# Six full tiles of pair rows and a stacked remainder in the first interaction layer of a recommender kernel

## The chip, the core and the metric

The kernel runs on one core of a Trainium2 chip. The metric is the device time of one launch in microseconds (us). A core has the engines TensorE (PE, its weight loads shown apart as PEld), VectorE (DVE), ScalarE (ACT), GpSimd (POOL) and SyncE (SP, here a queue of DMA issues). Each works through its own list in order; semaphores tie the lists together.

## What is computed

1024 samples have 39 table rows of 16 numbers each. Three interaction layers of 128 outputs follow, then a small dense tower:

```python
e = jnp.stack([tbl_f[ids[:, f]] for f in range(39)], axis=1)          # (1024, 39, 16)
def _cin_layer(X0, Xi, W, b):
    Wr = W.reshape(H, F0_, Fi)
    return jnp.einsum('hjk,bjd,bkd->bhd', Wr, X0, Xi) + b[None, :, None]
...
for W, b in ((W0, b0), (W1, b1), (W2, b2)):
    Xi = _cin_layer(X0, Xi, W, b)
    res.append(Xi.sum(axis=2))
h = jnp.concatenate([z, dense_ctx], axis=1)                           # 3*128 + 16
h = jnp.maximum(h @ W_top1 + b_top1, 0.0)
h = jnp.maximum(h @ W_top2 + b_top2, 0.0)
y = h @ W_top3
```

In layer 0 both factors are X0, so the weights of the pairs (j,k) and (k,j) are added beforehand and only 39 x 20 pairs are left: row j times row j+s, for the 20 shifts s.

## The kernel before, in words

The samples go in 8 batches (`BT`, index i) of 128. A batch is 16 tiles (`TPB`, index u) of 8 samples x 16 numbers = 128 columns; four tiles make a chunk (`CHUNKS` = 32, index q, tile d in it). For every tile layer 1 fills 10 PSUM banks (`NB`, step s), each by three matmuls of 512 columns (three products of the high and low parts of weights and data, L449 to L451); one bank has 384 columns. Five banks rotate: a bank's matmuls wait until the bank five steps back was read, by ACT at the steps 1, 4, 6, 9 (`prods`, L657) and by DVE at the other six (`acc`, L795 to L800). POOL adds ACT's four products (L354), folds them (L358), adds DVE's sum (L363) and makes `x2t` (L368), which PE uses two tiles later (`gram_tile`, L460). ACT's first product of a tile may not overwrite its buffer before POOL's first add of the tile ahead.

What belongs to the next chunk q+1 is woven in at the steps at = 10 d + s of the chunk q. DVE multiplies the pairs (`pair_products`, L764): seven tiles of 3 shifts x 39 rows = 117 rows, at steps 0, 4, ..., 24. PE multiplies them by the weights as full fp32 into bank `l0` (`layer0`, L425), at steps 6, 10, ..., 30, and turns X0 by four matmuls against the identity (`transpose_x0`, L416) at step 3; ACT copies that to `e_sc` (L623). SP loads the operands two chunks ahead: the left rows once per chunk (`load_x0a`, L250), the shifted rows once per tile (`load_x0s`, L255).

The dense tower of batch i-1 runs during batch i: layer 2 at the tiles 2 to 5 (L474), `top1` at tile 6 (L484 to L487), `top2` at tile 7 (L495), `top3` at tile 8 (L502). `top1` has in each of its four groups one matmul over the 16 dense inputs (L487); `top3` has a stationary operand one column wide.

POOL also starts the table lookups of the following batches, by software DMA, three per tile (L337): 24 fields at the tiles 0 to 7 for the next batch, 15 at the tiles 11 to 15 for the one after it; at the tiles 8 to 10 there are none. The program starts with 39 of them; the stores to DRAM, the loads of chunk 0, its pair products and its layer 0 follow. Meanwhile DVE adds up the layer 0 weights (L743) and PE turns all weights (L400).

Of the kernel before, what the change touches and what calls it, by code (L numbers as in the profile page):

```python
# [4 lines left out]
F32 = mybir.dt.float32  # L5
# [42 lines left out]
S_PAIR, S_MM, EVERY = 0, 6, 4  # L48
S_X1, S_XL = 32, 34
# [39 lines left out]
def cin_tower(nc, dense_ctx, ids, tables, W_top1, b_top1, W_top2, b_top2, W_top3,  # L89
# [3 lines left out]
    with ctx:  # L93
# [67 lines left out]
        small_loaded = sem("small_loaded")  # L161
        w0_summed = sem("w0_summed")
# [10 lines left out]
        b_loaded = [sem(f"b_loaded{t}") for t in range(T0)]  # L173
        pairs_made = sem("pairs_made")
        l0_mm = sem("l0_mm")
# [50 lines left out]

        @block.sync
        def _(sp):
# [68 lines left out]
            for t in range(T0):  # L297
                load_x0s(0, t)
# [555 lines left out]
```

## Time and profile before

| | us |
|---|---|
| median of 3 runs (lowest, highest) | 1369.62 (1369.18, 1371.06) |
| the profiled execution's own time | 1370.72 |
| its span in the trace | 1369.0 |
| busy: PE, DVE, ACT, POOL | 1312.0, 1026.3, 754.8, 1078.2 |
| first matmul of layer 1 | starts at 72.88 |

The trace's span begins with the first instruction and ends with the last, so 1.7 us of the execution's time lie outside of it. A matmul's busy time overlaps with its neighbours' in the array; what one costs is the distance from start to start in a stream without gaps, or its piece in the chain of waits, which is cut without overlaps. An fp32 matmul stands as two instructions, a transpose and one of layer 1's matmuls as one.

### The profile page before, as it was taken

The page shows a single profiled execution, that of the slowest core. Times are in us where ns is not written, and L with a number is a line of the kernel's source. Part 1 is how long each engine was busy: PE and PEld are TensorE (multiplying, and loading weights), DVE is VectorE, ACT ScalarE, POOL GpSimd, SP SyncE. Part 2 cuts the span into 40 slices and gives each one's busy share as a digit, 9 for nine tenths or more (in the row PEclk, how much of TensorE's full clock was granted, in tenths as well). Part 3 has the DMA queues.
Part 4 walks back from the last instruction along what each step waited for, and adds up shares of the span by engine and source line. Part 5 has one row for each costly group of instructions (what it writes and reads, how often), then busy time and mean ns, then how long its engine had stood idle before and what let it go on. Part 6 is the DMA issues. An engine that isn't in the chain of part 4 may idle for free.

```text
span 1369.0 us, 21766 instructions
## 1 busy us (share of the span) xinstructions
PE 1312.0 (96%) x5941; PEld 1012.6 (74%) x5941; DVE 1026.3 (75%) x3271; ACT 754.8 (55%) x2590; POOL 1078.2 (79%) x1088
## 2 busy tenths in 40 slices
PE   2499999999999999999999999999999999999998
PEld 2367677877778777787777777787777877777777
DVE  2178788768887688777887688866887768876883
ACT  2156565456655566555654566645665556654672
POOL 7678888887888878888788887888788887754573
PEclk9699999999999999999999999999999999999999
DMA  9431321113111131212212131111312112111000
GB/s 267 86 112 46 60 64 44 55 38 79 52 52 46 26 84 46 67 45 40 71 32 72 48 66 57 53 41 37 79 53 67 38 30 80 36 64 50 1 1 1
DMA packets 119818, 78.26 MB, mean 57 GB/s; under 512 B 83192, under 2 KB 88832, under 8 KB 119440
## 3 DMA queue, kind: packets, MB, share of 16 engines
q1 hardware_dynamic: 109712, 74.30, 19.7%
q0 software_dynamic: 9984, 2.58, 2.1%
q8 instruction: 47, 0.77, 0.2%
q14 instruction: 75, 0.61, 0.1%
HBM read 72.97 MB, written 3.87 MB: 56 GB/s over the span
## 4 chain that ended last, share of the span: by engine, by line
PE 86%; POOL 7%; DVE 3%; issue 2%; ACT 1%; DMA 1%; SPq 0%; POOLq 0%; DVEq 0%; ACTq 0%
PE y L449 19%; PE y L451 19%; PE y L450 19%; PE l L425 13%; PE tl L474 5%; PE gr L460 5%; POOL e_land L337 5%; DVE acc L800 2%; PE gr L416 1%; POOL psum L354 1%; PE tl L495 1%; PE tl L487 1%; PE tl L484 1%; POOL total L363 1%; POOL psum L358 1%
## 5 line engine op out<-in xcount | busy, mean ns | idle before, releaser
L800 DVE SCALAR_TENSOR_TENSOR acc<-y,e_sc,acc 128x128 f32<-128x128 f32 x2688 | 739.1, 343 | 183.4 <-PE y L451 181.3
L657 ACT ACTIVATE prods<-y,e_sc 128x128 f32<-128x128 f32 x2048 | 584.7, 372 | 529.0 <-PE y L451 397.5
L449 PE MATMUL y<-w1hi,x1hi 128*128 128x512 f32 (+1 forms) x1280 | 595.0, 465 | 6.2 <-DVE acc L800 4.1
L451 PE MATMUL y<-w1hi,x1lo 128*128 128x512 f32 (+1 forms) x1280 | 494.8, 387 | 0.0
L450 PE MATMUL y<-w1lo,x1hi 128*128 128x512 f32 (+1 forms) x1280 | 494.6, 386 | 0.0
L354 POOL TENSOR_TENSOR psum<-psum,prods 128x512 f32<-128x512 f32 x256 | 348.8, 1363 | 125.3 <-ACT prods L657 100.9
L337 POOL DMA_INDIRECT e_land<-in_tbl,ids_sb x312 | 306.3, 982 | 88.7 <-issue 63.7
L449 PEld LDWEIGHTS y<-w1hi,x1hi 128*128 128x128 f32 x1280 | 241.0, 188 | 94.6 <-issue 22.0
L450 PEld LDWEIGHTS y<-w1lo,x1hi 128*128 128x128 f32 x1280 | 241.4, 189 | 76.2 <-issue 35.8
L451 PEld LDWEIGHTS y<-w1hi,x1lo 128*128 128x128 f32 x1280 | 240.2, 188 | 48.8
L425 PE MATMUL l<-pairs,w0t 117*128 117x512 f32 x448 | 230.3, 597 | 0.3 <-DVE pairs L764 0.3
L764 DVE TENSOR_TENSOR pairs<-x0a,x0s 117x512 f32<-117x512 f32 x224 | 203.5, 909 | 21.5 <-DMA x0s<-x_scratch 20.0
L354 POOL TENSOR_TENSOR psum<-prods 128x512 f32<-128x512 f32 x128 | 165.6, 1294 | 29.5 <-ACT prods L657 29.4
L363 POOL TENSOR_TENSOR total<-psum,acc 128x256 f32<-128x256 f32 x127 | 100.7, 793 | 10.0
L795 DVE SCALAR_TENSOR_TENSOR acc<-y,e_sc,b1rep 128x128 f32<-128x128 f32 x128 | 44.4, 347 | 80.2 <-POOL total L363 53.9
L358 POOL TENSOR_TENSOR psum<-psum 128x256 f32<-128x256 f32 x128 | 98.7, 771 | 4.6
L425 PEld LDWEIGHTS l<-pairs,w0t 117*128 117x128 f32 x448 | 85.2, 191 | 20.1 <-issue 3.2
L474 PEld LDWEIGHTS tl<-gram,w2T 128*128 128x128 f32 x624 | 84.2, 193 | 12.2 <-issue 5.1
L460 PE MATMUL gr<-diag,x2t 128*128 128x320 f32 x256 | 90.5, 434 | 2.0 <-ACT e_sc L623 1.7
L636 ACT ACTIVATE diag<-e_sc,mask 128x156 f32<-128x156 f32 x256 | 88.3, 434 | 0.0
L474 PE MATMUL tl<-gram,w2T 128*128 128x128 f32 x624 | 85.8, 277 | 0.0
L460 PEld LDWEIGHTS gr<-diag,x2t 128*128 128x128 f32 x256 | 47.4, 188 | 39.7 <-issue 33.8
(80 smaller groups left out, 521.3 us busy)
## 6 DMA issues: line engine op xcount, KB each, us to landing
x0s<-x_scratch SPq DMA_DIRECT2D x224, 234.0 KB
x0a<-x_scratch SPq DMA_DIRECT2D x32, 234.0 KB
e_land<-in_tbl,ids_sb POOLq DMA_INDIRECT x312, 2.4
gram<-in_L_rec_W SPq DMA_DIRECT2D x2, 2496.0 KB, 12.4
x_scratch<-e_land SPq DMA_DIRECT2D x32, 104.0 KB, 3.9
w2T<-in_L_rec_W SPq DMA_DIRECT2D x2, 760.5 KB, 7.8
wt<-in_W_top SPq DMA_DIRECT2D x1, 768.0 KB
w2T<-in_L_rec_W SPq DMA_DIRECT2D x2, 370.5 KB, 7.7
```

The source lines that it names most:

```text
L337: pool.indirect_dma_start(out=e_land[:, f, :], out_offset=None, in_=tables[f], in_offset=bass.IndirectOffsetOnAxis(ap=ids_sb[:, f:f + 1], ...
L354: pool.tensor_tensor(psum4[:, :], left, prods[:, e + 1, :], ALU.add).then_inc(prods_added, 1)
L363: pool.tensor_tensor(total[:, :], psum2[:, :], acc[:, n % 2, :, :].rearrange("p m h -> p (m h)"), ALU.add).then_inc(folded, 1)
L425: pe.matmul(l0[:, :], lhsT=w0t[:, t, :], rhs=pairs[:, m % P_SLOTS, :], start=(t == 0), stop=(t == T0 - 1)).then_inc(l0_mm, 1)
L449: pe.matmul(bank[:, 0:w], lhsT=hi, rhs=w1hi[:, cols], start=True, stop=False)
L450: pe.matmul(bank[:, 0:w], lhsT=hi, rhs=w1lo[:, cols], start=False, stop=False)
L451: pe.matmul(bank[:, 0:w], lhsT=lo, rhs=w1hi[:, cols], start=False, stop=True).then_inc(ready, 1)
L460: pe.matmul(gr[:, 0:TB * JX], lhsT=x2t[:, n % X2_SLOTS, :], rhs=diag[:, q % 2, d, :, :].rearrange("p b j -> p (b j)"), start=True, stop=Tr ...
L474: ins = pe.matmul(tl[:, 0:P], lhsT=w2T[:, j, :], rhs=gram[k % 2][:, j, :], start=(j == 0), stop=(j == F - 1))
L657: ins = act.activation(prods[:, e, j * H:(j + 1) * H], bank[:, j * H:(j + 1) * H], ACT.Copy, scale=e_sc[:, q % 2, d, k * JB + j:k * JB + j ...
L764: dve.tensor_tensor(pairs[:, m % P_SLOTS, :], x0a[:, q % 2, :], x0s[0:PR, t, :], ALU.mult)\
L800: ins = dve.scalar_tensor_tensor(a, yj, x, a, ALU.mult, ALU.add)
```

## The change

Layer 0's pairs are laid out anew. The rows 0 to 31 with 4 shifts each make five tiles of 128 rows; the rows 32 to 38 with the first 18 shifts make a sixth (126 rows and two of zeros). The last 14 pairs (7 rows, 2 shifts) are split into a high and a low part and stacked three times (high with high weights, high with low weights, low with high weights), for two chunks together, in one tile `left_hl`; it is multiplied by `w0l` in a single matmul of layer 1's kind. DVE makes the `left` products and the low part, ACT the high part (`round_left`). The operands of the sixth tile (`x0r`) and of the rest (`x0l`) have loads of their own, two and, every other chunk, twelve. X0 is turned by four PE transposes from plain rows (`x0p`), loaded for it. The dense inputs and the last layer's weights are padded with zeros to 128. The diff, cut to its core:

```diff
@@ sizes and places
-SPT = 3
-T0 = -(-SHIFTS // SPT)
-PR = SPT * F
+J_WIDE, S_WIDE, T_WIDE = 32, 4, 5
+J_REST, S_REST = F - J_WIDE, 18
+LEFT_AT = (0, 32, 64)
+LEFT_CHUNKS = 2
+T_FULL = T_WIDE + 1
+T0 = T_FULL + 1
+LEFT_LOADS = 2 * LEFT_CHUNKS * len(LEFT_AT)
+S_LEFT_PAIR, S_LEFT_HI, S_LEFT_LO = 2, 5, 9
@@ SP
+            def load_x0r(q):
+                wait(sp, pairs_made, q * T_FULL)
+                for n, step in enumerate((0, ROW)):
+                    sp.dma_start(x0r[0:J_REST * S_REST, n, :], x0_rows(J_WIDE, q, [ROW, J_REST], [step, S_REST]))\
+                        .then_inc(b_loaded[T_WIDE], 16)
+            def load_x0l(q):
+                wait(sp, left_made, q // LEFT_CHUNKS)
+                for n in range(LEFT_LOADS):
+                    sp.dma_start(*left_load(q, n)).then_inc(l_loaded, 16)
+            def load_x0p(q):
+                if q:
+                    sp.wait_ge(gr_ready, esc_use(q - 1) + 1)
+                sp.dma_start(x0p[0:F, :], x0_rows(0, q, [ROW, F])).then_inc(p_loaded, 16)
...
+                sp.wait_ge(zeros_done, 6)
@@ PE
-                pe.wait_ge(a_loaded[q % 2], 16 * (q // 2 + 1))
+                pe.wait_ge(p_loaded, 16 * (q + 1))
                 for d in range(TPC):
-                    ins = pe.matmul(gr[:, d * F:(d + 1) * F], lhsT=x0a[:, q % 2, d * P:(d + 1) * P],
-                                    rhs=ident[0:PR, 0:SPT * (F - 1) + 1:SPT], start=True, stop=True)
+                    ins = pe.transpose(gr[:, d * P:(d + 1) * P], x0p[:, d * P:(d + 1) * P], ident[:, :])
...
+                else:
+                    u, c = divmod(q, LEFT_CHUNKS)
+                    pe.wait_ge(left_lo, u + 1)
+                    pe.matmul(l0[:, :], lhsT=w0l[:, c, :], rhs=left_hl[:, :], start=False, stop=True).then_inc(l0_mm, 1)
...
-                    ins = pe.matmul(tl[0:1, 0:P], lhsT=wt3[:, t:t + 1], rhs=h2T[:, t, :],
+                    ins = pe.matmul(tl[:, 0:P], lhsT=wt3[:, t, :], rhs=h2T[:, t, :],
@@ ACT
+            def round_left(q):
+                u = q // LEFT_CHUNKS
+                act.wait_ge(left_made, u + 1)
+                wait(act, l0_mm, q * T0)
+                act.activation(left_hl[:, :], left[:, :], ACT.Copy).then_inc(left_hi, 1)
...
+            act.wait_ge(zeros_done, 6)
+            act.wait_ge(e_stored, STORES)
+            for n in range(LEFT_LOADS):
+                act.dma_start(*left_load(0, n)).then_inc(l_loaded, 16)
@@ DVE
-            for s in range(SHIFTS, SPT * T0):
-                at = s // SPT * PR + s % SPT
-                dve.memset(w0s[:, at:at + SPT * (F - 1) + 1:SPT], 0.0).then_inc(w0_summed, 1)
+            for tile in (wt1d[:, :], wt3[:, :, :], dn[:, :], x0r[:, :, :], x0l[:, :, :], x0p[:, :]):
+                dve.memset(tile, 0.0).then_inc(zeros_done, 1)
+            dve.memset(w0s[:, :], 0.0).then_inc(w0_zeroed, 1)
...
+            def left_products(q):
+                u = q // LEFT_CHUNKS
+                dve.wait_ge(l_loaded, (u + 1) * 16 * LEFT_LOADS)
+                wait(dve, left_hi, u)
+                wait(dve, left_lo, u)
+                dve.tensor_tensor(left[:, :], x0l[:, 0, :], x0l[:, 1, :], ALU.mult).then_inc(left_made, 1)
+            def left_remainders(q):
+                dve.wait_ge(left_hi, q // LEFT_CHUNKS + 1)
+                rows = slice(LEFT_AT[2], LEFT_AT[2] + LEFT_CHUNKS * N_LEFT)
+                dve.tensor_tensor(left_hl[rows, :], left[rows, :], left_hl[rows, :].bitcast(F32), ALU.subtract)\
+                    .then_inc(left_lo, 1)
```

Three places show what moves. The first is DVE at the program's start, where the weights of layer 0 are added up (`w0s`, a part of `x0s`, from the raw weights that lie in `w2T`). Before:

```order
L733 MEMSET x0s 128x39
L740 COPY x0s<-w2T 128x39 [waits w0_loaded]
L743 TENSOR_TENSOR x0s<-w2T 128x39 x19
L748 TENSOR_TENSOR w1lo<-y,w1hi 128x512 [waits w_hi] x9
L748 TENSOR_TENSOR w1lo<-y,w1hi 128x384 [waits w_hi]
```

and in the changed kernel, from the zeroing of `w0s` to the first pair of sums and, after the "...", the last of them:

```order
L832 MEMSET x0s 128x1024
L842 COPY x0s<-w2T 128x32 [waits w0_loaded,w0_zeroed]
L842 COPY x0s<-w2T 128x7
L844 TENSOR_TENSOR x0s<-w2T 128x32
L844 TENSOR_TENSOR x0s<-w2T 128x7
...
L844 TENSOR_TENSOR x0s<-w2T 128x32
L844 TENSOR_TENSOR x0s<-w2T 128x7 x6
L849 TENSOR_TENSOR w0l<-y,w0l 28x256 [waits w_hi]
L855 TENSOR_TENSOR w1lo<-y,w1hi 128x512 [waits w_hi] x9
```

The unbroken train of sums grows from 19 instructions to 48, 19 of them 32 numbers wide and 29 of them 7.

The second is SP where chunk 0's operands are loaded, before:

```order
L233 DMA ids_sb<-in_ids 128x39
L250 DMA x0a<-x_scratch 117x1x512
L255 DMA x0s<-x_scratch 117x1x512 x7
L250 DMA x0a<-x_scratch 117x1x512
L255 DMA x0s<-x_scratch 117x1x512 x7
```

and now:

```order
L284 DMA ids_sb<-in_ids 128x39
L299 DMA x0a<-x_scratch 128x1x512
L303 DMA x0s<-x_scratch 128x1x512 x5
L309 DMA x0r<-x_scratch 126x1x512 x2
L322 DMA x0p<-x_scratch 39x512
L299 DMA x0a<-x_scratch 128x1x512
```

What PE turns first was the first load of the queue (`x0a`) and is now the ninth (`x0p`); beside it ACT issues twelve loads of 14 rows.

The third is DVE at the first tile of every second chunk, before (`acc` with y banks are the layer 1 sums):

```order
L764 TENSOR_TENSOR pairs<-x0a,x0s 117x512 [waits l0_mm,b_loaded0,a_loaded0]
L795 SCALAR_TENSOR_TENSOR acc<-y,e_sc,b1rep 128x128 [waits folded,yd_ready,gr_read]
L797 TENSOR_SCALAR acc<-y,e_sc 128x128
L800 SCALAR_TENSOR_TENSOR acc<-y,e_sc,acc 128x128 [waits macs] x2
L800 SCALAR_TENSOR_TENSOR acc<-y,e_sc,acc 128x128 [waits macs,yd_ready]
```

and now:

```order
L879 TENSOR_TENSOR pairs<-x0a,x0s 128x512 [waits b_loaded0,l0_mm,a_loaded0]
L923 SCALAR_TENSOR_TENSOR acc<-y,e_sc,b1rep 128x128 [waits folded,yd_ready,gr_read]
L925 TENSOR_SCALAR acc<-y,e_sc 128x128
L928 SCALAR_TENSOR_TENSOR acc<-y,e_sc,acc 128x128 [waits macs] x2
L887 TENSOR_TENSOR left<-x0l 128x512 [waits left_lo,left_hi,l_loaded]
L928 SCALAR_TENSOR_TENSOR acc<-y,e_sc,acc 128x128 [waits macs,yd_ready]
```

The `left` product stands between two sums of the first tile, and its low part (L892) follows at the end of that tile; the seventh pair product of each chunk is gone from the third tile.

## Rows read from the trace of the kernel before

**Rows 1.** The page's first part: busy us, share, instructions of each engine.
```profile
PE 1312.0 (96%) x5941; PEld 1012.6 (74%) x5941; DVE 1026.3 (75%) x3271; ACT 754.8 (55%) x2590; POOL 1078.2 (79%) x1088
```

**Rows 2.** The chain of waits, 380 to 545 us: start, us, what.
```profile
392.64 0.86 PE l L425 x2
393.74 0.24 PE y L450
...
427.54 0.82 PE gr L416 x8
...
452.52 0.41 PE tl L487 x2
452.94 0.42 PE tl L484 x2
...
475.88 0.53 PE tl L502 x4
476.41 0.43 PE y L449
```

**Rows 3.** The timeline of PE in `top1`: start, us, line, out<-in, idle before.
```profile
613.26 0.39 PE L485 MATMUL tl<-gram,wt 128*128 128x128 f32 x2
613.48 0.39 PE L486 MATMUL tl<-z2T,wt 128*128 128x128 f32 x2
```

**Rows 4.** The timeline of PE's weight loads while weights are turned.
```profile
27.39 0.42 PEld L400 LDWEIGHTS y<-ident,gram 128*128 128x128 f32 x4 [0.17 <-DVE w1lo L748]
```

**Rows 5.** The timelines of POOL, ACT, PE and PEld around a batch's start.
```profile
509.69 1.57 POOL L354 TENSOR_TENSOR psum<-psum,prods 128x512 f32<-128x512 f32 x1 [0.75 <-ACT prods L657]
...
547.52 1.30 POOL L354 TENSOR_TENSOR psum<-prods 128x512 f32<-128x512 f32 x1
...
548.93 1.14 ACT L657 ACTIVATE prods<-y,e_sc 128x128 f32<-128x128 f32 x4 [3.35 <-POOL psum L354]
...
550.41 0.78 PE L460 MATMUL gr<-diag,x2t 128*128 128x320 f32 x2 [0.25 <-ACT e_sc L623]
...
560.21 0.19 PEld L449 LDWEIGHTS y<-w1hi,x1hi 128*128 128x128 f32 x1 [0.41 <-ACT prods L657]
```

**Rows 6.** The timelines of ACT and PE at tile 3 of that batch.
```profile
579.13 1.14 ACT L657 ACTIVATE prods<-y,e_sc 128x128 f32<-128x128 f32 x4 [2.00 <-POOL psum L354]
...
582.00 0.70 PE L460 MATMUL gr<-diag,x2t 128*128 128x320 f32 x2
```

**Rows 7.** Waits, 500 to 661.35 us (one batch): total us, times, longest.
```profile
POOL psum L354 <- ACT prods L657: 12.4, 12, 2.1
```

**Rows 8.** The timeline of PE at tile 8 of the first batch.
```profile
154.95 0.78 PE L460 MATMUL gr<-diag,x2t 128*128 128x320 f32 x2 [0.22 <-ACT e_sc L623]
```

**Rows 9.** The timelines of DVE and POOL, twice side by side.
```profile
15.56 2.83 DVE L743 TENSOR_TENSOR x0s<-w2T 128x39 f32<-128x39 f32 x19
16.81 2.41 POOL L337 DMA_INDIRECT e_land<-in_tbl,ids_sb  x1 [0.30 <-issue]
...
400.85 1.56 POOL L337 DMA_INDIRECT e_land<-in_tbl,ids_sb  x1
400.89 0.68 DVE L764 TENSOR_TENSOR pairs<-x0a,x0s 117x512 f32<-117x512 f32 x1
```

**Rows 10.** Chunk 0: timelines of SP and PE; one window (busy of PE, PEld, DVE, ACT, POOL; clock; DMA).
```profile
56.98 0.97 SPq L250 DMA_DIRECT2D x0a<-x_scratch  x1
60.55 1.93 PE L416 MATMUL gr<-ident,x0a 117*128 117x39 f32 x8 [17.66 <-DMA x0a<-x_scratch]
62.79 8.43 PE L425 MATMUL l<-pairs,w0t 117*128 117x512 f32 x14 [0.32 <-DVE pairs L764]
66.00:70.00 4.00, 4.00 (x9) 1.67 (x8) 2.08 (x3) 0.00 (x0) 3.09 (x4) 0.85 0.92 274
72.88 0.47 PE L449 MATMUL y<-w1hi,x1hi 128*128 128x512 f32 x1 [1.66 <-DVE x1lo L770]
```

**Rows 11.** The timeline of DVE in tile 12, the first of a chunk.
```profile
516.10 1.13 DVE L800 SCALAR_TENSOR_TENSOR acc<-y,e_sc,acc 128x128 f32<-128x128 f32 x4 [1.49 <-PE y L451]
```

More of the change, by code:

```diff
@@ L68, in fields, with w0_places @@
     return min(JB, F - JB * k)
+def w0_places(s):
+    places = [(s // S_WIDE * P + s % S_WIDE, S_WIDE, 0, J_WIDE)]
+    if s < S_REST:
+        places.append((T_WIDE * P + s, S_REST, J_WIDE, J_REST))
+    else:
+        for c in range(LEFT_CHUNKS):
+            for at in LEFT_AT:
+                places.append(((T_FULL + c) * P + at + c * N_LEFT + s - S_REST, S_LEFT, J_WIDE, J_REST))
+    return places
+W0_SUMS = sum(len(w0_places(s)) for s in range(SHIFTS))
 def act_steps(n):
@@ L172, in cin_tower @@
         a_loaded = [sem("a_loaded0"), sem("a_loaded1")]
[L173 removed]
+        b_loaded = [sem(f"b_loaded{t}") for t in range(T_FULL)]
+        l_loaded = sem("l_loaded")
+        p_loaded = sem("p_loaded")
         pairs_made = sem("pairs_made")
+        left_made = sem("left_made")
+        left_hi = sem("left_hi")
+        left_lo = sem("left_lo")
         l0_mm = sem("l0_mm")
@@ L225, in parts, with x0_rows, left_load @@
             return p * PART, (p + 1) * PART
+        def x0_rows(row, q, *dims):
+            return bass.AP(tensor=x0_dram.tensor, offset=x0_dram.offset + row * ROW + q * 512, ap=[*dims, [1, 512]])
+        def left_load(q, n):
+            n, c = divmod(n, LEFT_CHUNKS)
+            block, operand = divmod(n, 2)
+            at = LEFT_AT[block] + c * N_LEFT
+            row, step = ((J_WIDE, 0), (J_WIDE + S_REST, ROW))[operand]
+            return x0l[at:at + N_LEFT, operand, :], x0_rows(row, q + c, [ROW, J_REST], [step, S_LEFT])
         @block.sync
@@ L296, in _ @@
             load_x0a(0)
-            for t in range(T0):
+            for t in range(T_WIDE):
                 load_x0s(0, t)
+            load_x0r(0)
+            load_x0p(0)
             load_x0a(1)
-            for t in range(T0):
+            load_x0p(1)
+            for t in range(T_WIDE):
                 load_x0s(1, t)
+            load_x0r(1)
             for q in range(CHUNKS):
@@ L316, in _ @@
                     load_x0a(q + 2)
-                    for t in range(T0):
+                    if (q + 2) % LEFT_CHUNKS == 0:
+                        load_x0l(q + 2)
+                    for t in range(T_WIDE):
                         load_x0s(q + 2, t)
+                        if t == 1:
+                            load_x0p(q + 2)
+                    load_x0r(q + 2)
             store_y(BT - 1)
@@ L801, in layer1_bank @@
                     ins.then_inc(macs, 1)
-            for t in range(T0):
+            for t in range(T_FULL):
                 pair_products(0, t)
+                if t == T_FULL - 2:
+                    left_products(0)
+            left_remainders(0)
             split_x1(0)
```

142 lines of the change are left out of this document (88 added, 54 removed).

## The prediction

> **What bounds the kernel now.** I read the busy times first: PE has 1312.0 of 1369.0 us [rows 1]; layer 1 starts at 72.88 [rows 10], and of the time before it PE can only use a part, so it is close to full from there on. So a microsecond less on PE should be a microsecond less in all, unless another engine stands right behind it. For that I read the timelines over a whole batch, and there POOL stands right behind it. At the end of tile 11 of a batch POOL still waits for ACT's products (the add at 509.69, idle before it 0.75 us) [rows 5]. Then, with three table lookups in each tile, it doesn't rest until tile 7 of the next batch, and it falls back: at 547.52 it makes the first add of tile 15 while PE is already in tile 0 of the next batch; ACT has waited 3.35 us for that add and starts at 548.93; PE's `gram_tile` waits behind it (0.25 us before 550.41), and one tile on a bank waits again (0.41 us before 560.21) [rows 5]. From tile 2 on PE has layer 2 and `top1` to do as well and is the slower one: at tile 3 ACT starts at 579.13, ends 1.14 us later, and PE needs the bank only after 582.00 + 0.54 us [rows 6], 2.3 us of slack. By tile 7 POOL waits again; over the batch it waits 12.4 us in 12 places [rows 7]. So **from the end of tile 11 to tile 1 of the next batch POOL sets the pace, and PE in the rest.** The first batch has no dense tower, and POOL has lookups in its tiles 0 to 7: PE still waits at tile 8 (0.22 us before 154.95) [rows 8], so there POOL sets the pace from the start.
>
> **What PE saves.** An fp32 tile of layer 0 takes 0.86 us in the stream, a matmul of layer 1's kind 0.24 [rows 2]. Seven tiles become six and one of that kind: 0.86 - 0.24 = 0.62 us per chunk. The rows 128 instead of 117 are no longer stream, so I take 0 for them. Turning X0 takes 0.82 us in eight instructions [rows 2]; four PE transposes have a weight load every 0.105 us (0.42 for four) [rows 4], so 0.44: 0.38 us less per chunk. In `top1` a pair of full 128 x 128 instructions takes 0.22 us (613.26 to 613.48) [rows 3], the pair with 16 rows 0.41, and the full pair behind it 0.42 [rows 2]. Padded, all should take 0.22: 4 x (0.19 + 0.20) = 1.6 us per batch. The last layer's four take 0.53 and the matmul behind them 0.43 [rows 2]; at 0.105 and 0.24 that is 0.3 us less. Together 4 x (0.62 + 0.38) + 1.6 + 0.3 = **5.9 us per batch with a dense tower.**
>
> The Trainium skill speaks against the padding: its page "TensorE: Matmul & The Clock Gate", section "LDWEIGHTS (loading the stationary operand)", has a load's time go by its columns alone, not by its rows. By that, 16 rows cost what 128 do, and widening the last layer from 1 column to 128 costs time instead of saving it. Rows 2 and 3 disagree for the rows: 0.41 against 0.22 with the same 128 columns.
>
> **How much of it arrives.** Where POOL sets the pace nothing does. Between the end of tile 11 and tile 0's step 6 lie two of the transposes' savings and one of layer 0's: 2 x 0.38 + 0.62 = 1.4 us per batch that only make PE wait longer. What lies at tiles 3, 4, 7, 8 and 11 arrives: 0.62 + 0.38 = 1.0 us at tiles 3 and 4 stays inside the slack of 2.3 us, and POOL's 12.4 us of waits carry the rest. So a batch gains 5.9 - 1.4 = 4.5 us. Five batches (1 to 5) gain that: 22.5. Batch 6 starts no lookups in tiles 11 to 15, so it keeps all 5.9. Batch 7 has no next one: three of its four chunks weave in work, and with tile 0's share counted to batch 6 it gains 3 x 0.62 + 2 x 0.38 + 1.9 = 4.5. The first batch gains only tile 11's 0.62. Sum: 22.5 + 5.9 + 4.5 + 0.6 = **33.5 us less**. The last batch's tail is left at 0.
>
> POOL itself changes a little. A lookup that meets a DVE product with both inputs in SBUF is held until about 0.85 us behind the product's end: the one at 400.85 took 1.56 us beside a product of 0.68 [rows 9], so up to 0.7 us are lost. Per chunk there are as many such products as before (six and, every second chunk, two, for seven). But in the stretch that POOL rules, tile 12 gets both of the new ones and tile 14 loses one: one more, 0 to 0.7 us, I take 0.3, six times: **1.8 us more**.
>
> **DVE, ACT, SP in the loop.** DVE's per-chunk products stay the same in number, and ACT gets one copy every second chunk; both have idle time [rows 1]. In tile 12 DVE waits 1.49 us for PE before its fifth bank [rows 11], which covers the `left` product (0.68 us by the usual pair product [rows 9]); its low part at the tile's end is covered by the stretch where POOL rules. I take 0, and if that cover is gone about 0.7 us in each of the 15 places, 10 us. SP has on average 15 loads per chunk instead of 8, at 0.97 us at most [rows 10], under 15 of a chunk's (1369.0 - 72.88) / 32 = 40 us, two chunks ahead: 0. SP's new wait (for the zeros) has the weights' and the first stores' DMAs queued behind it; SP comes to it behind eleven loads, and DVE has nothing but the memsets to do until 15.56 [rows 9]: 0.
>
> **The start.** Two things lie on the path here. First, a train of DVE sums (15.56, 2.83 us long) held a lookup from 16.81 to 19.22, to 0.83 us behind the train's end [rows 9]; the lone product at 400.89 did the same, its end plus 0.85 us. The train grows from 19 to 48 instructions of 32 or 7 numbers. Bounds: each as long as now (0.149 us, 7.2 us in all) or in proportion to its width (3.1). As a narrow instruction isn't free I take 5.7: the lookups, which everything behind them waits for, end 2.9 us later, 0.3 to 4.4.
>
> The skill's page "SBUF — State Buffer", section "Who interferes with whom", says that such a two-input product doesn't keep POOL from writing a lookup's descriptors. By it this term would be 0 and the time 2.9 us lower; rows 9 show the block twice.
>
> Second, the operands of chunk 0. Before, PE turned X0 from the first load (issued 56.98, landed 60.55) and started layer 0 at 62.79 [rows 10]. Now it waits for the ninth, with 6 x 262 + 2 x 258 + 80 KB ahead or in it and ACT's 344 KB beside it: 2.5 MB at the 274 GB/s of that window [rows 10] are 9.2 us; with 2.7 us for a load to begin to land (3.6 less 0.9 for its own 240 KB) X0 is there at 56.98 + 11.9 = 68.9, and 67.6 if ACT's loads don't delay it. The transposes take 1.0 us at the lower clock. Layer 0 took 8.4 us [rows 10], the first part at the clock's lower level (1.2 GHz; 0.85 granted over 66 to 70 [rows 10]). Six tiles and the remainder take 6 x 0.86 + 0.24 = 5.4 us at the upper level and twice that at the lower; the nearest is what it took before, so 8.2. The end is 78.1 instead of 71.2: 6.9 us later (3 to 10). Together **the first matmul of layer 1 comes 9.8 us later**, at about 82.7, and all behind it too, as the first batch follows ACT's products from its first tile.
>
> **The sum.** Span 1369.0 - 33.5 + 1.8 + 9.8 = 1347.1 us. With the 1.7 us outside the span 1348.8; the profiled execution (1370.72) was 1.1 above the median of the runs, so the median should come to 1347.7.
>
> **Rivals.**
> - *POOL lets PE go, or the start is cheap.* If the loads land early (+3) and the sums cost nothing, 1369 - 33.5 + 1.8 + 3 + 0.6 = 1341; if PE's waits at POOL dissolve as well (6 x 1.4), 1333. For it: only two of the waits in rows 5 are PE's. Against: both come right behind POOL's.
> - *POOL rules more of the batch.* If the tiles 3, 4 and 7 give nothing either, five batches lose 0.62 + 0.38 + 0.62 = 1.6: 1356. For it: POOL is busy 1078.2 us. Against: 12.4 us of waits in rows 7.
> - *The padding gives nothing* (the skill's rule on rows and columns, as above): seven times 1.9 us are gone, 1361. Rows 2 and 3 speak against it.
> - *It doesn't do what it says:* if the matmul of the remainder takes as long as an fp32 tile, 0.62 us is gone in the 23 places that count, 14 us: 1362. Against: its operands are of layer 1's type.
> - *Slower:* DVE, ACT and DVE hand the remainder to and fro in the first tile of every second chunk, and a late hand-over holds the sums behind it, which free PE's banks. If nothing covers the two products (0.68 us each [rows 9]), and ACT's copy between them queues behind one of ACT's products (1.14 us [rows 5]), a place costs 2.5 us, 15 of them 37 us: 1385. From 1.5 us per place it is no longer faster. Against: DVE's 1.49 us of idle time in tile 12 [rows 11].
>
> **Chances.** The forecast (1341 to 1354) 0.50; cheap start or free PE 0.18; POOL rules more 0.13; padding without gain 0.05; remainder at full price 0.04; slower 0.10. The range takes in the forecast, most of the cheap start and POOL's case, and the edge of the padding's: 1335 to 1361, with about 0.1 left out on either side. A measurement of this kernel tells 0.2% (2.7 us) from no change; within that I see 0.04, between the last cases; faster 0.87, slower 0.09.
>
> **What would show it.** In the changed profile: the single remainder matmul with 0.24 us to the next start; four X0 transposes in about 0.44; `top1` pairs all at 0.22; ACT's wait for POOL at tile 0 as long as before and PE's wait behind it 1.4 us longer; the first matmul of layer 1 at about 82.7; a lookup of about 5 us at the start. A batch far from the middle should take about 4.3 us less. Wrong would be: waits of PE for DVE in tile 12 or 4, PE waiting for loads in the loop, or a start that is not late.

## The result and the profile after

The changed kernel took 1347.08 us (median of 4 runs, 1345.97 to 1347.98) where the kernel before took 1369.49 on the same chip (1369.18 to 1371.06): a ratio of 0.9835, 95% interval 0.982 to 0.9849. The profiled execution took 1347.33 us, its span is 1345.5. The forecast was 1347.7 (1335 to 1361). The sum was right to 0.6 us, but its terms were not: what the loop gave was forecast too high, and the start and the tail too dear, and these errors cancel.

I divide the span at rows that both kernels have: the first matmul of layer 1, and the first matmul of `top2` (tile 7) in each of the batches 1 to 7. The last two of these `top2` rows, first of the kernel before, then of the changed one; all rows of a timeline here read start us, us, engine, line, operation, out<-in, count, idle time before and what ended it:

```profile
1112.57 1.84 PE L495 MATMUL tl<-h1T,wt 128*128 128x128 f32 x15
1273.10 1.95 PE L495 MATMUL tl<-h1T,wt 128*128 128x128 f32 x16
```

```profile
1099.05 1.72 PE L578 MATMUL tl<-h1T,wt 128*128 128x128 f32 x14
1253.42 1.83 PE L578 MATMUL tl<-h1T,wt 128*128 128x128 f32 x15
```

The distance, 160.53 us before and 154.37 now, is the period of the one batch pair without early lookups (those that POOL starts in tiles 11 to 15). The column "forecast" is the prediction's 33.5 less, 1.8 more and 9.8 more, laid out by the tiles that it named.

| stretch | before, us | after, us | difference | forecast |
|---|---|---|---|---|
| start of the span to the first layer-1 matmul | 72.88 | 79.52 | +6.6 | +9.8 |
| from there to `top2` in batch 1 | 231.56 | 228.42 | -3.1 | -3.5 |
| five periods with early lookups | 161.34, 161.35, 162.75, 161.34, 161.35 | 157.83, 157.89, 159.70, 157.82, 157.87 | -17.0 | -21.0 |
| the period without | 160.53 | 154.37 | -6.2 | -5.9 |
| from the last `top2` to the end | 95.90 | 92.08 | -3.8 | -1.3 |
| together | 1369.0 | 1345.5 | -23.5 | -21.9 |

So the loop gave 4 us less than forecast, and the start and the tail gave 5.7 more. The page's busy line, to set beside [rows 1], has PE down by 45.9 us (from 1312.0) and POOL up by 13.1 (from 1078.2):

```profile
PE 1266.1 (94%) x5782; PEld 984.9 (73%) x5782; DVE 1027.9 (76%) x3308; ACT 761.2 (57%) x2607; POOL 1091.3 (81%) x1088
```

PE's prices came out, read from start to next start. Timeline of PE in the changed kernel: the four transposes of X0, the remainder's matmul, and a 16-row product of `top1`, now padded:

```profile
473.60 0.60 PE L495 MATMUL gr<-ident,x0p 128*128 128x128 f32 x4
473.95 0.42 PE L532 MATMUL y<-w1hi,x1hi 128*128 128x384 f32 x1
...
534.36 0.39 PE L509 MATMUL l<-left_hl,w0l 128*128 128x512 f32 x1
534.58 0.39 PE L532 MATMUL y<-w1hi,x1hi 128*128 128x512 f32 x1
...
612.43 0.39 PE L570 MATMUL tl<-dnT,wt1d 128*128 128x128 f32 x2
612.65 0.39 PE L567 MATMUL tl<-z0T,wt 128*128 128x128 f32 x2
```

The turn of a chunk keeps PE for 0.35 us (forecast 0.44), the remainder for 0.22 (0.24), the padded pair for 0.22, where before it was 0.41 and 0.42 behind it [rows 2].

Around a batch's start, the place of [rows 5], POOL, DVE and PE now read (timelines of the three):

```profile
508.33 1.59 POOL L430 TENSOR_TENSOR psum<-psum,prods 128x512 f32<-128x512 f32 x1 [0.76 <-ACT prods L748]
510.07 1.23 POOL L413 DMA_INDIRECT e_land<-in_tbl,ids_sb  x1
515.46 0.87 POOL L444 TENSOR_TENSOR x2t<-total 128x128 f32<-128x128 f32 x1
517.73 3.32 POOL L430 TENSOR_TENSOR psum<-psum,prods 128x512 f32<-128x512 f32 x2
509.72 0.75 DVE L887 TENSOR_TENSOR left<-x0l 128x512 f32<-128x512 f32 x1
515.33 0.68 DVE L879 TENSOR_TENSOR pairs<-x0a,x0s 128x512 f32<-128x512 f32 x1
517.09 1.05 DVE L892 TENSOR_TENSOR left_hl<-left,left_hl 28x512 fp32r<-28x512 f32 x1
548.06 0.51 PE L532 MATMUL y<-w1hi,x1hi 128*128 128x512 f32 x1 [1.53 <-DVE acc L928]
550.10 0.78 PE L543 MATMUL gr<-diag,x2t 128*128 128x320 f32 x2 [0.22 <-ACT e_sc L707]
```

and POOL in the same tiles of the kernel before:

```profile
516.53 0.46 POOL L368 TENSOR_TENSOR x2t<-total 128x128 f32<-128x128 f32 x1
518.36 2.98 POOL L354 TENSOR_TENSOR psum<-psum,prods 128x512 f32<-128x512 f32 x2
521.48 1.23 POOL L337 DMA_INDIRECT e_land<-in_tbl,ids_sb  x1
```

From tile 11's last add to tile 0's `gram_tile` it was 509.69 to 550.41 before [rows 5], 40.72 us; now it is 508.33 to 550.10, 41.77. The stretch got longer although PE has less to do in it. The new products stand in it: the lookup at 510.07 takes 1.23 us beside `left`, where the next takes 0.94. But the kernel before has a lookup of 1.23 in this stretch too (521.48; the changed kernel's first lookup of that tile takes 0.96), so the lookups cancel. What is longer are POOL's other instructions. `x2t` takes 0.87 and 0.79 in two tiles where it took 0.46 each (0.74 us more), and what stands beside it is not a new product but a pair product (515.33 beside 515.46). The two adds from 517.73 on, with `left_hl` beside the first, take 3.32 instead of 2.98; the next tile's two take 2.72 instead of 2.99. In tile 14 `total` loses 0.34 and the fold gains 0.53. These make 1.0 us, and they come again within 0.1 us in four of the other five batches of this kind. Over the whole run a product of DVE overlaps by more than 0.1 us with 6 of the 127 `x2t` before and with 30 now; the six took 0.78 to 1.01, the 121 others 0.45 to 0.47. PE waits 1.53 us at 548.06 for DVE, which itself has just waited 1.54 for POOL's `total`; with the 0.22 before 550.10 it idles 1.75 us here, where it idled 0.25 before [rows 5]. Over the whole run ACT waits 178.3 us for POOL's adds, before 125.6.

At the start, to set beside [rows 9] and [rows 10] (timelines of DVE, POOL, SP and PE; then two windows with the busy time of PE, PEld, DVE, ACT, POOL, the granted clock, DMA share and GB/s):

```profile
15.63 4.87 DVE L844 TENSOR_TENSOR x0s<-w2T 128x32 f32<-128x32 f32 x48
16.77 0.95 POOL L413 DMA_INDIRECT e_land<-in_tbl,ids_sb  x1 [0.30 <-issue]
55.45 0.56 SPq L299 DMA_DIRECT2D x0a<-x_scratch  x1
70.40 1.12 PE L495 MATMUL gr<-ident,x0p 128*128 128x128 f32 x4 [27.74 <-DMA x0p<-x_scratch]
79.52 0.47 PE L532 MATMUL y<-w1hi,x1hi 128*128 128x512 f32 x1 [1.66 <-DVE x1lo L898]
70.00:74.00 4.00, 3.60 (x8) 2.11 (x9) 0.69 (x1) 0.30 (x1) 3.09 (x4) 0.58 0.28 59
74.00:78.00 4.00, 3.86 (x10) 1.52 (x8) 2.58 (x4) 0.73 (x2) 1.44 (x2) 1.00 0.94 262
```

No lookup is held by the train of 48 sums, so X0's first load is issued at 55.45, 1.5 us before 56.98. PE then waits for the plain rows until 70.40.

### The profile page after: what moved, and what is told of

The parts are those of the page before. It is cut to its first block, busy times and chain, and to the rows that moved or that the text cites. A ratio compares the mean times of both kernels' runs of the same rounds, so it can differ in the third digit from the quotient of the medians.

```text
span 1345.5 us, 21705 instructions
## 1 busy us (share of the span) xinstructions
PE 1266.1 (94%) x5782; PEld 984.9 (73%) x5782; DVE 1027.9 (76%) x3308; ACT 761.2 (57%) x2607; POOL 1091.3 (81%) x1088
## 4 chain that ended last, share of the span: by engine, by line
PE 74%; POOL 14%; DVE 6%; issue 4%; DMA 1%; ACT 1%; SPq 0%; POOLq 0%; DVEq 0%; ACTq 0%
PE y L532 17%; PE y L534 17%; PE y L533 17%; PE l L504 10%; POOL e_land L413 7%; PE tl L557 5%; PE gr L543 4%; POOL psum L430 4%; DVE acc L928 3%; POOL psum L434 2%; POOL total L439 1%; PE tl L578 1%; DVE pairs L879 1%; PE gr L495 1%; DMA x0p<-x_scratch 1%
## 5 line engine op out<-in xcount | busy, mean ns | idle before, releaser
L532 PE MATMUL y<-w1hi,x1hi 128*128 128x512 f32 (+1 forms) x1280 | 582.7, 455 | 18.1 <-DVE acc L928 13.9
L504 PE MATMUL l<-pairs,w0t 128*128 128x512 f32 x384 | 196.5, 595 | 0.0
L879 DVE TENSOR_TENSOR pairs<-x0a,x0s 128x512 f32<-128x512 f32 x160 | 133.7, 836 | 28.6 <-DMA x0s<-x_scratch 18.4
L434 POOL TENSOR_TENSOR psum<-psum 128x256 f32<-128x256 f32 x128 | 104.0, 812 | 4.7
L504 PEld LDWEIGHTS l<-pairs,w0t 128*128 128x128 f32 x384 | 72.4, 190 | 15.8 <-issue 2.7
```

The source lines that it names most:

```text
L434: pool.tensor_tensor(psum2[:, :], psum4[:, 0:2 * H], psum4[:, 2 * H:4 * H], ALU.add).then_inc(folded, 1)
L504: pe.matmul(l0[:, :], lhsT=w0t[:, t, :], rhs=pairs[:, m % P_SLOTS, :], start=(t == 0), stop=False).then_inc(l0_mm, 1)
L532: pe.matmul(bank[:, 0:w], lhsT=hi, rhs=w1hi[:, cols], start=True, stop=False)
L879: dve.tensor_tensor(pairs[:, m % P_SLOTS, :], left_one, right_one, ALU.mult).then_inc(pairs_made, 1)
```

## Experiments

All are edits of one of the two kernels, single ones but for two runs of the start. The periods of those that act in the loop, as above:

| kernel | five periods with early lookups, us | without |
|---|---|---|
| changed | 157.83, 157.89, 159.70, 157.82, 157.87 | 154.37 |
| unpadded | 159.51, 159.54, 161.42, 159.53, 159.60 | 156.26 |
| X0 by plain matmuls | 159.00, 159.06, 160.54, 158.98, 159.04 | 156.23 |
| remainder as an fp32 tile | 159.82, 159.90, 160.74, 159.86, 159.82 | 157.04 |
| changed, early lookups left out | 154.37, 154.37, 154.38, 154.37, 154.37 | 154.37 |
| before, early lookups left out | 160.52, 160.53, 160.53, 160.52, 160.53 | 160.53 |
| `left` moved ahead | 157.24, 157.25, 157.95, 157.22, 157.76 | 155.13 |
| lookups spread | 156.74, 154.71, 156.19, 154.75, 156.32 | 154.38 |

### One part undone at a time: what each gives

**The padding.**

```
-wt1d = sb("wt1d", [P, TOP1])
+wt1d = sb("wt1d", [ND, TOP1])
...
-wt3 = sb("wt3", [P, TOP2 // P, P])
+wt3 = sb("wt3", [P, TOP2 // P])
...
-dn = sb("dn", [P, P])
-dnT = sb("dnT", [P, P])
+dn = sb("dn", [P, ND])
+dnT = sb("dnT", [ND, P])
...
```

> The changed kernel with the small operands unpadded again: the dense rows of W_top1 and of the dense input on 16 partitions, W_top3 as one column a tile, everything else as changed. My theory (a 16-row operand and the weight load behind it cost 0.41 and 0.42 us where a full one costs 0.22): 1.6 us a tower for top1 and 0.3 for the last layer come back, 1.9 x 7 towers in the loop = 13.3, 15.2 if the tower in the tail counts too: 1360.4 to 1362.3 us against 1347.1. Rival (a load's time goes by columns alone, the padding gave nothing): 1347 within 1.5 us, top1's pairs still 0.22 us.

Measured 1362.93 us (1362.0 to 1364.59), 0.9959 of before (0.9945 to 0.9973), so 15.9 more than the changed kernel. The period without early lookups grew by 1.89 us, the five others by 1.65 to 1.73. The theory holds and the rival falls: the pair is back at 0.41 from start to next start. Timeline of PE in `top1`:

```profile
614.86 0.48 PE L570 MATMUL tl<-dnT,wt1d 16*128 16x128 f32 x2
615.27 0.49 PE L567 MATMUL tl<-z0T,wt 128*128 128x128 f32 x2
...
616.14 0.48 PE L570 MATMUL tl<-dnT,wt1d 16*128 16x128 f32 x2
```

From one 16-row pair to the next it is 1.28 us, in the padded kernel 4 x 0.22, so the full pairs behind it lose as well. The tail from the last `top2` on takes 96.11 us instead of 92.08, and of these 4.0 us only part is the pairs: behind the last tower's 16-row pairs the granted clock falls in this execution. Windows of the unpadded kernel (from the last 16-row pair on), of the changed kernel at the work behind it, of the kernel before, and of the kernel before without early lookups (described below):

```profile
1339.20:1342.70 3.50, 2.97 (x12) 2.16 (x11) 0.00 (x0) 0.44 (x1) 0.00 (x0) 0.55 0.00 0
```

```profile
1329.30:1333.50 4.20, 4.20 (x41) 4.20 (x39) 0.00 (x0) 0.00 (x0) 0.00 (x0) 1.00 0.02 4
```

```profile
1349.00:1351.90 2.90, 2.37 (x11) 1.86 (x11) 0.00 (x0) 0.44 (x1) 0.00 (x0) 0.77 0.03 6
```

```profile
1342.30:1345.20 2.90, 2.37 (x14) 1.62 (x14) 0.00 (x0) 0.44 (x1) 0.00 (x0) 1.00 0.00 0
```

Layer 2's 78 matmuls there take 8.87 us in the changed kernel, 9.85 before and 10.63 unpadded. But the last of the four has the same 16-row pairs as the kernel before, keeps 1.00 (2.4 GHz) and takes 8.87. Of the four traces with 16-row pairs three fall here, the third being that of the longer train of sums below (10.91 us); of the ten with padding none does. So the fall goes with the 16-row pairs, but they alone don't bring it about, and what else is needed no run shows.

**X0's transposes.**

```
-ins = pe.transpose(gr[:, d * P:(d + 1) * P], x0p[:, d * P:(d + 1) * P], ident[:, :])
+ins = pe.matmul(gr[:, d * P:d * P + F], lhsT=x0p[:, d * P:(d + 1) * P], rhs=ident[:, 0:F],
+                start=True, stop=True)
```

> The changed kernel with one instruction different: the four turns of X0 for a chunk are plain fp32 matmuls against 39 columns of the identity instead of transposes, from the same plain rows. My theory: 0.82 us for the four where the transposes take 0.44, so +0.38 a chunk, of which the chunks turned in tiles 4 and 8 of a batch count and those in tiles 0 and 12 lie in the stretch where POOL sets the pace: 16 x 0.38 = 6.1, with the start 6 to 7: 1353 to 1354 us. Rival 1 (PE sets the pace throughout): 31 x 0.38 = 11.8, 1359. Rival 2 (the price of before hung on the repeated rows, not on the matmul's form): 1347 within 1.5.

Measured 1357.29 (1355.84 to 1358.07): 10.2 more, between theory and rival 1. The timeline gives a price of 0.80 for the eight against 0.35 for the four:

```profile
433.45 0.98 PE L495 MATMUL gr<-ident,x0p 128*128 128x39 f32 x8
434.25 0.42 PE L533 MATMUL y<-w1hi,x1hi 128*128 128x384 f32 x1
```

0.45 x 4 chunks is 1.8, and the free period grew by 1.86: PE's price is settled, and it hung on the instruction's form, not on the repeated rows. The other periods grew by 1.17 in four of five, so not two but some 2.6 of the four chunks count. At the start, at the lower clock, the eight take 1.93 us instead of 1.12, and the first layer-1 matmul came 2.3 us later; I had allowed 0 to 1 for that.

**The remainder.**

```
-pe.matmul(l0[:, :], lhsT=w0l[:, c, :], rhs=left_hl[:, :], start=False, stop=True).then_inc(l0_mm, 1)
+pe.matmul(l0[:, :], lhsT=w0f[:, c, :], rhs=left[:, :], start=False, stop=True).then_inc(l0_mm, 1)
...
```

> The changed kernel with the 14 remaining rows multiplied as one full fp32 tile (weights in one block only, products unrounded); the rounding and the remainder are still computed on ScalarE and VectorE, but nothing reads them. So TensorE alone is charged: 0.86 instead of 0.23 us a chunk, +0.63. My theory: chunks whose last tile stands in tiles 3, 7 and 11 of a batch count, the one in tile 15 lies where POOL sets the pace: 24 x 0.63 = 15: 1362. Rival 1 (all 32 count): +20: 1367. Rival 2 (the split matmul costs as much as a full one): 1347 within 1.5.

Measured 1361.82 (1360.56 to 1363.29): 14.7 more. The free period grew by 2.67, which is 4 x 0.67, and four of the five others by 1.95 to 2.04, which is 3 x 0.67. So three of four count where POOL has early lookups and all four where it has none, as forecast.

### POOL's share

```
-                if u >= TPB - EARLY and i + 2 < BT:
-                    for m in range(GATHERS):
-                        gather((u - TPB + EARLY) * GATHERS + m)
```

(with the counts that SP waits for lowered to match)

> The changed kernel without the 15 lookups that GpSimd issues in tiles 11 to 15 of batches 0 to 5 for the batch after next (the rows of batches 2 to 7 then hold old embeddings in 15 fields: that part of the gather is left out). My theory (GpSimd sets the pace from the end of tile 11 to tile 1 of the next batch while it issues these): every batch period falls from 157.8 to that of the one batch that has none, 154.4; over the six batches about 3.4 to 3.5 each and 5.3 in the one of 159.7, together 22 to 23: 1324 to 1326 us. Rival (these lookups are hidden): 1345 to 1347.

> The kernel before, without the same lookups (same part of the gather left out). My theory: PE was slower there and GpSimd nearly hidden, so the periods fall only from 161.35 to 160.5: about 0.8 x 6 and 1.4 in one of them, 5 to 7 us: 1363 to 1365 us. The two kernels without these lookups then differ by 38 to 40 us, where with them they differ by 22.4: what GpSimd takes back of the change is the difference, some 16 us. Rival (GpSimd takes back nothing): both fall alike, the difference stays 22. A second question in the same run: at the start nothing is changed, so if the lookup at 16.8 us takes 2.4 us again it is no accident of one execution.

Measured 1324.17 (1323.36 to 1325.76) and 1364.05 (1362.98 to 1365.42), 0.9667 and 0.9958 of before. Every period of the changed kernel is then 154.37, every one of the kernel before 160.53. `top2` of batches 1 and 2 in the changed kernel without them:

```profile
303.22 1.95 PE L580 MATMUL tl<-h1T,wt 128*128 128x128 f32 x16
457.59 1.61 PE L580 MATMUL tl<-h1T,wt 128*128 128x128 f32 x13
```

This is the cleanest number of the study: **PE's own gain is 6.16 us a batch, and of each period POOL's stretch holds 3.5 us in the changed kernel against 0.8 before.** Without early lookups the two kernels are 39.9 us apart, with them 22.4. The longer third period (159.70, 162.75 before) goes too; why that one is longer stays open.

**Moving the new products out of POOL's stretch.** The table of steps put the `left` work into tile 12 (and 4); here it goes into tile 11 (and 3), with two buffers:

```
-S_LEFT_PAIR, S_LEFT_HI, S_LEFT_LO = 2, 5, 9
+S_LEFT_PAIR, S_LEFT_HI, S_LEFT_LO = 30, 35, 38
-left_hl = sb("left_hl", [P, 512], F32R)
+left_hl = sb("left_hl", [P, 2, 512], F32R)
...
```

> The changed kernel with the pair of remaining-row products, its rounding and its low part made in tile 11 (and 3) instead of tile 12 (and 4), into one of two buffers, so that VectorE's two extra products stand ahead of GpSimd's stretch of tiles 11 to 1. My theory (those two products held GpSimd's add by 0.25 us and two adds by 0.6 and lengthened its stretch from 40.7 to 41.8 us): 1.05 us in each of six batches, 6 us: 1340 to 1342 us. Rival 1 (the stretch is longer for another reason): 1346 to 1348. Rival 2 (the rows land too late for tile 11 and VectorE waits for them): slower, 1348 to 1360.

Measured 1344.44 (1343.62 to 1344.85), 0.9804 of before (0.9791 to 0.9817): some 2.6 us less, not 6. Four of the five periods fell by 0.59 or more (the third by 1.75), one by 0.1, and the free one rose by 0.76. In that one PE now waits once for DVE, 0.4 us, which the changed kernel's PE doesn't do there; the rest of the rise I can't place. Timelines of POOL and PE:

```profile
507.78 1.28 POOL L430 TENSOR_TENSOR psum<-psum,prods 128x512 f32<-128x512 f32 x1 [0.75 <-ACT prods L748]
514.61 0.46 POOL L444 TENSOR_TENSOR x2t<-total 128x128 f32<-128x128 f32 x1
548.73 0.78 PE L543 MATMUL gr<-diag,x2t 128*128 128x320 f32 x2 [0.21 <-ACT e_sc L707]
```

The stretch is 40.95 us here, against 41.77 in the changed kernel and 40.72 before, and both `x2t` take 0.46 again. So of the 1.05 us 0.8 come with the place of the `left` work, and the larger part of that not because POOL waits for the new products but because pair products meet other instructions of POOL. Tile 14's fold stays at 1.26. In tile 11 the products have a price of their own.

**Fewer lookups in the stretch.** All the work is done, 18 instead of 21 lookups stand between tile 11 and tile 1:

```
-EARLY_FIELDS = GATHERS * EARLY
+EARLY_AT = {11: 2, 12: 2, 13: 3, 14: 2, 15: 3}
+EARLY_FIELDS = sum(EARLY_AT.values())
...
```

> The changed kernel, all of the work done, with GpSimd's 39 lookups of a batch laid out as 2, 2, 3, 2, 3 in tiles 11 to 15, three in each of tiles 0 to 8 (before: three in each of tiles 11 to 15 and 0 to 7), so 18 instead of 21 in the stretch from tile 11 to tile 1. My theory (GpSimd's pace in this stretch is what makes a period 157.8 instead of 154.4): 3 lookups of 1.25 us with their gap are 3.75 a batch, more than the 3.45 lost, so the periods fall to 154.4 to 155.5, in six batches 14 to 22 us: 1325 to 1333 us. Rival 1 (it is the length of single tiles with three lookups, not the sum): 2 of 5 tiles still have three: about a third of it, 1340. Rival 2 (the stores of a batch come one tile later, and VectorE waits for its first rows in tile 12): 1345 to 1365.

Measured 1336.56 (1332.96 to 1339.4), 0.9764 of before (0.975 to 0.9777): 10.5 less than the changed kernel, less than hoped. Two periods come down to 154.7, PE's own to 0.4 us; the three others stay at 156.2 to 156.7. In two of these, the first and the last, rival 2 shows: the later lookups push the stores back, and PE stands waiting for the next batch's plain rows in tile 12 (1.14 and 1.70 us). Timeline of PE in the first:

```profile
351.36 0.63 PE L497 MATMUL gr<-ident,x0p 128*128 128x128 f32 x4 [1.14 <-DMA x0p<-x_scratch]
```

### The start

**The plain rows first.**

```
+load_x0p(0)
 load_x0a(0)
 for t in range(T_WIDE):
     load_x0s(0, t)
 load_x0r(0)
-load_x0p(0)
```

> The changed kernel with the load of the plain X0 rows of chunk 0 issued ahead of the operand loads instead of behind them. My theory (at the start TensorE waits for these rows until 70.4 us with three product tiles ready since 63.3): it turns them by about 60, multiplies product tiles as they come, and what ends the start is the rest's loads at 69 to 71 us: first layer-1 matmul at 74 to 76 instead of 79.5, 3.5 to 5.5 us less: 1341.6 to 1343.6 us. Rival (the operand loads come later by what this load comes sooner, or the clock's ramp takes it back): first layer-1 matmul at 78 to 80, 1345.5 to 1347.5.

Measured 1347.65 (1346.65 to 1348.27): no change. PE turns X0 at 57.41 instead of 70.40, and the gain is lost twice: the remaining rows land only at 72.55, and PE's clock, at 1.00 while it multiplied, falls in the wait for them. Timelines of PE and DVE, and three windows:

```profile
57.41 1.12 PE L495 MATMUL gr<-ident,x0p 128*128 128x128 f32 x4 [14.45 <-DMA x0p<-x_scratch]
73.90 2.08 PE L504 MATMUL l<-pairs,w0t 128*128 128x512 f32 x2 [6.41 <-DVE pairs L879]
72.55 0.69 DVE L887 TENSOR_TENSOR left<-x0l 128x512 f32<-128x512 f32 x1 [6.39 <-DMA x0l<-x_scratch]
66.00:70.00 4.00, 1.49 (x4) 0.38 (x2) 0.15 (x1) 0.00 (x0) 3.09 (x4) 1.00 1.03 237
70.00:74.00 4.00, 0.10 (x1) 0.10 (x1) 1.36 (x3) 0.63 (x1) 3.09 (x4) 0.65 0.73 192
74.00:78.00 4.00, 2.40 (x3) 0.73 (x3) 1.46 (x3) 0.69 (x1) 1.14 (x2) 0.50 0.53 136
```

The first layer-1 matmul is at 78.06, 1.5 us earlier, but it and those behind it run at the lower level first (0.50, 1.2 GHz); at `top2` of batch 1, 0.55 us of the gain are left.

Both moves together (`left` ahead, plain rows first):

> The two together: they act in different places, so the sum of the two differences, about 10 to 11 us: 1336 to 1338 us. If either rival holds, that much less.

Measured 1344.63 (1344.23 to 1345.33): that of the `left` move alone, since the other move gave nothing.

**Plain rows first and chunk 1's loads held until chunk 0's have landed**, on the kernel with the lookups spread:

```
+load_x0p(0)
 load_x0a(0)
...
 load_x0r(0)
-load_x0p(0)
+sp.wait_ge(l_loaded, 16 * LEFT_LOADS)
+sp.wait_ge(b_loaded[T_WIDE], 32)
 load_x0a(1)
```

> The last one, and at the start the plain rows of chunk 0 loaded first and chunk 1's loads held until all of chunk 0's have landed. My theory (with the plain rows first, the start ended with the loads of the remaining rows at 72.5, which shared the DMA engines with chunk 1's, and TensorE's granted clock fell back to 0.5 in the wait): the rows land by 67 to 69, first layer-1 matmul at 72 to 74 instead of 79.5, the clock at full soon after: 4 to 7 us below the kernel with the lookups spread alone, if chunk 1's loads come in time. Rival (chunk 1's later loads hold VectorE in tile 0, or the clock takes it back): within 1.5 us of it.

Measured 1332.55 (1328.81 to 1334.4), 0.972 of before (0.9704 to 0.9736), 4.0 less than the spread alone in the median; the two ranges overlap a little, and the spans of the two profiled executions, 1330.7 and 1331.1, are hardly apart. The remaining rows are there at 70.19 instead of 72.55, and PE waits 3 us, not 6.4. Timelines of DVE and PE:

```profile
70.19 0.69 DVE L891 TENSOR_TENSOR left<-x0l 128x512 f32<-128x512 f32 x1 [2.81 <-DMA x0l<-x_scratch]
71.67 1.12 PE L508 MATMUL l<-pairs,w0t 128*128 128x512 f32 x2 [2.97 <-DVE pairs L883]
1127.37 0.63 PE L499 MATMUL gr<-ident,x0p 128*128 128x128 f32 x4 [1.39 <-DMA x0p<-x_scratch]
```

Layer 1 starts at 74.68, 4.8 us earlier than in the changed kernel, a little later than I expected, and again its first matmuls run at the lower clock; at `top2` of batch 1 2.6 us are left against the spread kernel. Its last period, 156.89, is 2.5 us longer than PE's own, and 2.0 of it are PE's waits: 1.39 us for the next batch's plain rows (the last row shown) and 0.61 for DVE. It has the lowest median of the study, 14.5 us below the changed one.

**Does a train of DVE sums hold a lookup?** The prediction took that from one train and one lone product; the changed kernel's train held none. First the train of before, four times as long:

```
+for n in range(3):
+    dve.tensor_tensor(spare[:, 3 * s + n, :], diagonal[:, s, :], other, ALU.add)
 dve.tensor_tensor(dst, diagonal[:, s, :], other, ALU.add).then_inc(w0_summed, 1)
```

> The kernel before with each of VectorE's 19 sums for W0 made four times (three times into a buffer that nothing reads), so that the train of sums at the start is 4 times as long, to about 24 to 27 us. Theory of the prediction (a lookup that meets the train is held until its end): one lookup of about 8 to 10 us, or several above 1 us, and x0's stores 6 to 8 us later. Rival (the train holds no lookup; the one of 2.41 us had another cause): no lookup longer than 2.5 us, stores within 1.5 us of 54.3. The whole: 1369 to 1371, or 1377 by the first theory.

The lookup that meets it takes 10.27 us, up to 27.11, the train's last sum ends at 26.29 (one execution, 1380.91 us, some 4 above the 1377 of the theory; stores of X0 at 62.29 instead of 54.29). Timelines of POOL and DVE:

```profile
16.84 10.27 POOL L338 DMA_INDIRECT e_land<-in_tbl,ids_sb  x1 [0.30 <-issue]
26.06 0.23 DVE L746 TENSOR_TENSOR x0s<-w2T 128x39 f32<-128x39 f32 x1
```

In the kernel before without early lookups, whose start is untouched, the lookup at 16.70 took 2.41 us again. So the prediction's rule is right for this train, to the hundredth: the hold ends 0.82 us behind it, as 0.83 in [rows 9]. Then the changed kernel with its sums in another order, the 32-column ones first:

```
-for s in range(SHIFTS):
+for s, half in [(s, half) for half in range(2) for s in range(SHIFTS)]:
...
-    for at, step, j, n in w0_places(s):
+    for at, step, j, n in (w0_places(s)[1:] if half else w0_places(s)[:1]):
```

> The changed kernel with VectorE's 48 sums for W0 in another order: the 20 of 32 columns first, then the 28 of 7 columns, where the change alternates them. In the kernel before the unbroken train of 39-column sums held a lookup to its end, in the changed one none was held. Theory (the short sums between leave GpSimd its moment to write): now a lookup is held until the wide ones end, one of 1.3 to 2.5 us near 16.8. Rival (the narrower sums never hold one): all lookups at 0.94 to 0.95. The whole within 2 us of 1347 either way.

```profile
15.62 2.54 DVE L844 TENSOR_TENSOR x0s<-w2T 128x32 f32<-128x32 f32 x19
18.15 2.48 DVE L844 TENSOR_TENSOR x0s<-w2T 128x7 f32<-128x7 f32 x29
16.84 2.15 POOL L413 DMA_INDIRECT e_land<-in_tbl,ids_sb  x1 [0.31 <-issue]
19.30 0.94 POOL L413 DMA_INDIRECT e_land<-in_tbl,ids_sb  x1 [0.31 <-issue]
```

The hold is back: 16.84 to 18.99, 0.83 us behind the last wide sum (15.62 + 2.54 = 18.16), and the train of 7-column sums holds nothing. One execution took 1347.31 us, the span again 1345.5. So wide sums one behind the other hold a lookup, and the short ones, alternating with them in the change, let it through. The cost is small: the stores come 1.3 us later than in the changed kernel (54.12 instead of 52.78), the first layer-1 matmul 1.45 later (80.97), `top2` of batch 1 0.7 later, and the span is the same. So a delay at the start need not arrive at the end, as the prediction took it ("and all behind it too").

## Why the prediction was right, and where it wasn't

**What bounds the kernel** was right: POOL from the end of tile 11 to tile 1, PE elsewhere. The two kernels without early lookups show it from both sides.

**What PE saves** (5.9 us a batch): right, 6.16 measured. Part by part, in the free period: padding 1.89 (forecast 1.6 + 0.3), layer 0's tile 2.67 (2.48), X0 1.86 (1.52, since four transposes take 0.35, not 0.44). These sum to 6.4, 0.3 more than both kernels without early lookups differ by; why is not shown. By the rule of the Trainium skill that a weight load goes by its columns alone ("TensorE: Matmul & The Clock Gate", "LDWEIGHTS (loading the stationary operand)"), I had the padding give nothing as a rival. For the load's own record the trace of the unpadded kernel agrees: 0.18 us with 16 rows, 0.19 with 128. But the price is the distance to the next start, and that is 0.41 us with 16 rows and 0.22 with 128: 15.9 us in all, the tail's clock included.

**How much of it arrives** (4.5 us a batch less 0.3): too much, 3.5 arrived. Not the rule of which tiles count failed (the fp32 remainder counted in just the three of four that it named; X0's turns in 2.6 instead of two), but the size of **POOL's stretch**: +0.3 forecast, +1.05 measured. I had counted the new products as one more that can hold a lookup. The lookups lost nothing net; POOL's adds, a fold and `x2t` did, beside a new product in one place and beside pair products, moved in time, in the others, and I had no term for either. Moving the `left` work gave 0.8 of the 1.05 back. Together that is 17.0 us in five periods instead of 21.0.

**DVE, ACT, SP in the loop** at 0: right for waits of PE. DVE waits for no `left` load there, and the free period of 154.37 has the `left` work in it. The slower rival (1385) is out.

**The start** (+9.8): +6.6. The lookup's hold was the wrong step: +2.9 forecast, -1.5 measured, 4.4 us apart. The rule was right, but I applied it to a train of another kind: every wide sum in it has a short one behind it. The section "Who interferes with whom" of the Trainium skill's page "SBUF — State Buffer" gave the nearer number for this term, 0 instead of 2.9, but not for its reason: lookups of 2.41, 10.27 and 2.15 us show that wide sums one behind the other do hold a lookup. The loads were the opposite error: 11.9 us forecast from the first issue to the plain rows' landing, 70.40 - 55.45 = 14.95 measured: I had priced them by their bytes at one window's rate. Layer 0's part behind it, 9.2 forecast with the transposes, took 7.5 (70.40 to 77.90): the clock rose to 1.00 within it.

**The tail** at 0: it gave 2.5 us beyond the forecast's 1.3. I had left out that the last tower's padded pairs are on the path. And in the profiled execution of the kernel before, the clock fell behind its 16-row pairs; in the one without early lookups, where it didn't, the tail took 94.2 us and not 95.9, so 1.7 of the 3.8 us go with that.

**The sum** met the time because the start and the tail (5.7 us too dear) paid for POOL's stretch (4.1 too cheap). That it came to 0.6 us is luck. The sign and the size are not: PE's gain was read from its own rows and measured so (6.16 for 5.9).

## What to carry to other kernels

Where two engines stand close behind each other, price the saving on the bounding one, then ask what the same change adds to the second in the stretch that it rules, and count slowed neighbours, and instructions that are moved in time, as well as new ones: here that took 1 us of 6 a batch. Leaving out the second engine's suspected work in both kernels tells in two runs what is gained and what is given back; doing it later, as the spread lookups do, gave 10.5 us with all work done. A wait taken away at the start is worth nothing if the engine then idles for the next load and its clock falls.

## What I had not expected of the hardware

- A lookup's hold ends 0.82 to 0.83 us behind the last wide sum, whether the train is 2.5, 2.8 or 10.9 us long, while sums of 7 columns, alone or between wide ones, hold nothing.
- In the tail the granted clock fell to 0.77 behind four 16-row pairs (0.55 in the unpadded kernel, which has the same pairs), in three of the four traces that have them, and stayed at 1.00 in all ten with padded ones: 1.0 to 2.0 us on layer 2's 78 matmuls. In the loop, where layer 1's matmuls lie around the same pairs, the page's slices show 9 (90% or more) throughout.
- Twelve loads of 28 KB kept ACT's queue for 10.3 us and SP's for 9.2 (0.72 to 0.86 each, gaps and all); five of 256 KB kept SP's for 3.34, 0.67 each. At these sizes a load's bytes don't tell what it costs the queue.
- A product that only comes at another time can cost as much as a new one: GpSimd's `x2t` took 0.45 to 0.47 us alone, 0.78 to 1.01 with one of VectorE's products beside it (kernel before).
